# Chosen experts fetched per group by SyncE, and regrouped split products in the mixture half

## The edit

XV now uses only the two chosen experts of each sample. SyncE reads each chosen index into a register and starts two transfers for it, one of V for q, k and v (v_sel) and one of U and S (u_sel). GpSimd puts upper part and rest together again (XP, x_plain), and XV multiplies in plain F32, four samples side by side in the bank's rows. The gate is spread over a second small tile (gown). The loads and splits of the old vT for q, k and v go. V has its two F32 products behind all its split ones. In the orders OM stands beside QK or V, TC goes behind MT, the logits move to the middle of the second sub-block, and the gate's factors to the head of the fourth.

```diff
 MIXTURE_ORDER = dict(
     pe=(
-        ("OM", -1, 0), ("TC", 0, 0), ("QK", 1, 1), ("MT", 0, 2), ("XT", 2),
-        ("AV", 0, 1), ("S", 0, 2), ("QK", 1, 2), ("G", 2, 0), ("TN", 0, 1), ("OUT", 0, 0), ("M", 0, 3),
-        ("OM", -1, 1), ("TC", 0, 1), ("QK", 1, 3), ("MT", 0, 3),
-        ("AV", 0, 2), ("S", 0, 3), ("G", 2, 1), ("V", 1, 0), ("TN", 0, 2), ("OUT", 0, 1), ("M", 1, 0),
-        ("OM", -1, 2), ("TC", 0, 2), ("V", 1, 1), ("MT", 1, 0),
-        ("AV", 0, 3), ("S", 1, 0), ("G", 2, 2), ("XV", 2, 0), ("TN", 0, 3), ("OUT", 0, 2), ("M", 1, 1),
-        ("OM", -1, 3), ("TC", 0, 3), ("XV", 2, 1), ("XV", 2, 2), ("MT", 1, 1),
+        ("OM", -1, 0), ("QK", 1, 1), ("MT", 0, 2), ("TC", 0, 0), ("XT", 2),
+        ("AV", 0, 1), ("S", 0, 2), ("G", 2, 0), ("QK", 1, 2), ("TN", 0, 1), ("G", 2, 1), ("OUT", 0, 0), ("M", 0, 3),
+        ("OM", -1, 1), ("QK", 1, 3), ("MT", 0, 3), ("TC", 0, 1),
+        ("AV", 0, 2), ("S", 0, 3), ("V", 1, 0), ("TN", 0, 2), ("OUT", 0, 1), ("M", 1, 0),
+        ("OM", -1, 2), ("V", 1, 1), ("MT", 1, 0), ("TC", 0, 2),
+        ("G", 2, 2), ("AV", 0, 3), ("S", 1, 0), ("XV", 2, 0), ("XV", 2, 1), ("TN", 0, 3), ("OUT", 0, 2), ("M", 1, 1),
+        ("OM", -1, 3), ("XV", 2, 2), ("TC", 0, 3), ("MT", 1, 1),
     ),
...
     pool=(
-        ("QM", 1, 0), ("QM", 1, 1), ("KM", 1, 0), ("KM", 1, 1), ("G", 2, 1), ("LN", 3), ("HB", 1),
+        ("QM", 1, 0), ("QM", 1, 1), ("KM", 1, 0), ("XP", 2), ("KM", 1, 1), ("G", 2, 1), ("LN", 3), ("HB", 1),
     ),
...
-                        products.append((u_w[name][:, cols], xvs[tensor][:]))
+                        products.append((u_sel[g % 2][:, tensor * D + cc * 128:tensor * D + (cc + 1) * 128], xvs[tensor][:]))
...
-                        if mix:
-                            products.append((xvs[2][:, cols], u_w["v"][:]))
-                        mm = accumulate(ps[0:T, i * D:(i + 1) * D], *products)
+                        mm = accumulate(ps[0:T, i * D:(i + 1) * D], *products, first=not (mix and i), last=not mix, shared=mix)
+                    for i in range(2 if mix else 0):
+                        cols = slice((2 * n + i) * T, (2 * n + i + 1) * T)
+                        mm = accumulate(ps[0:T, i * D:(i + 1) * D], (xvs[2][:, cols], u_sel[g % 2][:, 2 * D:3 * D]), first=False, shared=True)
                     mm.then_inc(v_filled.sem, 1)
...
                 def XV(g, n):
                     ps = next_a(("XV", g, n, 0), xvs_ready, g, n)
                     if n == 0:
-                        low_ready.wait(pe, g, KC - 1)
-                    products = []
+                        x_ready.wait(pe, g, 0)
+                        v_selected.wait(pe, g, 2 * G - 1)
                     for kc in range(KC):
-                        at = (slice(None), kc)
-                        products += split_products("vT_" + PROJ[n], at, g % 2, at, True)
-                    accumulate(ps[:, 0:GT], *products).then_inc(xv_filled.sem, 1)
+                        for s in range(G):
+                            rows = v_sel[:, 2 * s:2 * s + 2].rearrange("p i (r c) -> p (i r) c", r=R)
+                            mm = nc.tensor.matmul(ps[2 * R * s:2 * R * (s + 1), 0:T],
+                                                  rows[:, :, n * KC + kc], x_plain[:, kc, s * T:(s + 1) * T],
+                                                  start=kc == 0, stop=kc == KC - 1, skip_group_check=True)
+                    mm.then_inc(xv_filled.sem, 1)
...
+                        u_selected.wait(dve, g - 1, 2 * G - 1)
                         nc.vector.max_index(topi[:], top[:], ps[0:G, 0:E]).then_inc(top_ready.sem, 1)
                     else:
                         gt_filled.wait(dve, g, 0)
-                        for i in range(4):
-                            nc.vector.tensor_scalar(cT[:, i, span(g)], ps[:, 0:G], col("svals", i), None,
-                                                    ALU.mult).then_inc(cT_ready.sem, 1)
+                        nc.vector.tensor_scalar(cT[:, 3, span(g)], ps[:, 0:G], col("svals", 3), None,
+                                                ALU.mult).then_inc(cT_ready.sem, 1)
+                        u_selected.wait(dve, g, 2 * G - 1)
+                        xvs_ready.wait(dve, g - 1, 2)
+                        for i in range(3):
+                            nc.vector.tensor_scalar(w_sel[:, i], ps[:, G:2 * G], u_sel[g % 2][:, 3 * D + i:3 * D + i + 1],
+                                                    None, ALU.mult).then_inc(cT_ready.sem, 1)
...
+                    chained(9, nc.gpsimd.tensor_tensor(
+                        gown[:], gval[:].unsqueeze(1).unsqueeze(3).broadcast_to([G, G, 2, R]),
+                        ident[0:G, 0:G].unsqueeze(2).unsqueeze(3).broadcast_to([G, G, 2, R]), ALU.mult))
+
+                def XP(g):
+                    low_ready.wait(pool, g, KC - 1)
+                    xv_filled.wait(pool, g - 1, 2)
+                    nc.gpsimd.tensor_tensor(x_plain[:], xnT[g % 2][:].bitcast(F32), xnT_low[g % 2][:].bitcast(F32), ALU.add
+                                            ).then_inc(x_ready.sem, 1)
...
+                def select(g):
+                    top_ready.wait(sp, g, 1)
+                    xv_filled.wait(sp, g - 1, 2)
+                    v_filled.wait(sp, g - 2, 1)
+                    for s in range(G):
+                        for i in range(2):
+                            chosen = sp.value_load(topi[s:s + 1, i:i + 1], min_val=0, max_val=E - 1)
+                            at = slice((2 * s + i) * R, (2 * s + i + 1) * R)
+                            sp.dma_start(v_sel[:, 2 * s + i], A["v_sel"][chosen]).then_inc(v_selected.sem, 16)
+                            sp.dma_start(u_sel[g % 2][at], A["u_sel"][chosen]).then_inc(u_selected.sem, 16)
+
+                for g in range(NG, NG + 3):
+                    select(g)
                 for g in range(NG, LAST):
+                    if g + 3 <= LAST:
+                        select(g + 3)
                     res_ready.wait(sp, g, G - 1)
```

More of the change, by code:

```diff
@@ L50 @@
 NCOLS = 22
-MIXES, RESTS = 8, 7
+MIXES, RESTS = 5, 4
+SEL = G * 2 * R
+VSEL, USEL = 3 * KC * R, 3 * D + 3
 ROWS = ("bproj", "g2", "b2", "ob")
@@ L98 @@
 LINEAR_ONLY = ("ET", "EX", "TS", "TE", "GA", "OUT")
-MIXTURE_ONLY = ("HB", "G", "XV", "M", "MT", "MX", "KM", "OV", "OM")
+MIXTURE_ONLY = ("HB", "XP", "G", "XV", "M", "MT", "MX", "KM", "OV", "OM")
 FIRST_ORDER = dict(
@@ L197 @@
     pe=(
[L198 to L201, removed]
+        ("AV", 0, 0), ("S", 0, 1), ("OV", -1), ("QK", 1, 0), ("TN", 0, 0), ("M", 0, 2), ("OM", -1, 0), ("QK", 1, 1),
+        ("MT", 0, 2), ("TC", 0, 0),
+        ("AV", 0, 1), ("S", 0, 2), ("QK", 1, 2), ("TN", 0, 1), ("M", 0, 3), ("OM", -1, 1), ("QK", 1, 3), ("MT", 0, 3),
+        ("TC", 0, 1),
         ("AV", 0, 2), ("S", 0, 3), ("TN", 0, 2), ("V", 1, 0), ("M", 1, 0), ("OM", -1, 2), ("TC", 0, 2), ("MT", 1, 0),
@@ L306, in layer_event @@
             return LayerEvent(sem(f"{name}_lin"), sem(f"{name}_mix"), per_group)
-        hid, ident, upper, lower, plain, u_w = (k[n] for n in ("hid", "ident", "upper", "lower", "plain", "uT"))
+        hid, ident, upper, lower, plain, v_sel = (k[n] for n in ("hid", "ident", "upper", "lower", "plain", "v_sel"))
         wraw, wg, xvo_high, xvo_low, gwide, cT = (
@@ L324, in network @@
         two = sb("two", [128, PCH, 2])
[L325 to L328, removed]
+        with ExitStack() as first:
+            wsum, ybias, yt, *z = (first.enter_context(nc.sbuf_tensor(name, [128, D], F32))
+                                   for name in ("wsum", "ybias", "yt", "z0", "z1"))
+        x_plain = sb("x_plain", [128, KC, GT])
+        w_sel = sb("w_sel", [128, 3, G])
+        gown = sb("gown", [G, G, 2, R])
+        sb("z_rest", [128, 5 * D - KC * GT - 3 * G - SEL])
+        u_sel = [sb(f"u_sel{p}", [SEL, USEL]) for p in range(2)]
         pstat = sb("pstat", [128, BLOCKS, 2, 6])
@@ L443, in network @@
         h1_ready, lg_filled = mixture_event("h1_ready"), mixture_event("lg_filled")
-        top_ready, gate = mixture_event("top_ready", 2), mixture_event("gate", 9)
+        top_ready, gate = mixture_event("top_ready", 2), mixture_event("gate", 10)
         gexp_ready = mixture_event("gexp_ready")
@@ L454, in network @@
         mpart = mixture_event("mpart", 2 * G)
+        v_selected, u_selected = mixture_event("v_selected", 2 * G, 16), mixture_event("u_selected", 2 * G, 16)
+        x_ready = mixture_event("x_ready")
         w_loaded, cols_loaded, rows_loaded = sem("w_loaded"), sem("cols_loaded"), sem("rows_loaded")
@@ L535, in split_products, with accumulate @@
                     return list(pairs) if weights_stay else [(b, a) for a, b in pairs]
-                def accumulate(ps, *products, first=True, last=True):
+                def accumulate(ps, *products, first=True, last=True, shared=False):
                     for n, (lhsT, rhs) in enumerate(products):
                         mm = nc.tensor.matmul(ps, lhsT, rhs, start=first and n == 0,
```

(50 more changed lines are left out.)

## The computation

```python
pooled = hidden_states.mean(axis=1)
logits = relu(pooled @ gw1.T + gb1) @ gw2.T + gb2
top_vals, top_idx = top_k(logits, 2)                 # 2 of E = 8 experts per sample
gates = softmax(top_vals, axis=-1)
def _svd_moe(x, Wm, U, S, V, b, idx, gates):         # for q, k, v and o
    main = einsum('bsd,od->bso', x, Wm)
    Ug, Sg, Vg = U[idx], S[idx], V[idx]
    xv = einsum('bsd,bkrd->bksr', x, Vg)             # D = 256 to R = 16 for each chosen expert
    xvs = xv * Sg[:, :, None, :]
    eo = einsum('bksr,bkor->bkso', xvs, Ug)
    return main + einsum('bkso,bk->bso', eo, gates) + b
```

## Baseline

| What | Value |
|---|---|
| Median of three runs | 597.33 us (596.63 to 597.36) |
| Profiled execution: time, span | 597.8 us, 595.5 us |
| TensorE busy (matmul) | 561.8 us, 94% |
| VectorE, ScalarE, GpSimd busy | 418.3, 259.7, 242.5 us |
| TensorE's share of the chain that ended last | 81% |
| First and last xvs write of the mixture | 239.0 and 525.4 us |

### One profiled run, no edit

One profiled execution on the slowest core, in us unless ns is written; L12 is line 12 of the kernel. 1 busy time (PEld: TensorE's weight loads), 2 busy tenths in 40 slices (PEclk: granted clock), 3 DMA queues, 4 the chain that ended last, 5 costly groups with the idle time before them and its releaser, 6 DMA issues.

```text
span 595.5 us, 14579 instructions
## 1 busy us (share of the span) xinstructions
PE 561.8 (94%) x6022; PEld 440.8 (74%) x6022; DVE 418.3 (70%) x1045; ACT 259.7 (44%) x511; POOL 242.5 (41%) x278
## 2 busy tenths in 40 slices
PE   5789999999999999899999999999999999999797
PEld 2577677888877877677677787787787877877576
DVE  7778899888887787558566666486576666474664
ACT  2354445365464553422644444535435344424242
POOL 5375437234171442255443452533334425516000
PEclk9879999999999999999999999999999999999999
DMA  8340622000000000000000001000010010010012
GB/s 305 103 160 2 195 96 73 1 12 10 1 12 1 2 1 1 2 1 2 2 2 2 2 1 32 2 13 21 2 34 1 1 34 1 1 32 2 2 34 63
DMA packets 10605, 18.81 MB, mean 32 GB/s; under 512 B 1902, under 2 KB 7966, under 8 KB 10541
## 3 DMA queue, kind: packets, MB, share of 16 engines
q1 hardware_dynamic: 9819, 17.80, 8.8%
q0 software_dynamic: 672, 0.05, 0.3%
q10 hardware_dynamic: 50, 0.04, 0.0%
HBM read 12.94 MB, written 3.74 MB: 28 GB/s over the span
## 4 chain that ended last, share of the span: by engine, by line
PE 81%; DVE 13%; ACT 2%; DMA 1%; issue 1%; SPq 0%; POOL 0%; DVEq 0%
PE psA L540 36%; PE psS L596 14%; PE psO L675 9%; PE psO L540 8%; PE psN L686 4%; DVE mtop L973 3%; PE psN L696 3%; PE psS L614 2%; DVE probs L965 2%; PE psA L550 2%; PE psA L630 1%; ACT q_full L820 1%; DMA hid<-z 1%; DMA wraw<-in_w_proj 1%; DVE ctxt L1032 1%
## 5 line engine op out<-in xcount | busy, mean ns | idle before, releaser
L1252 POOL TENSOR_SCALAR q_half<-q_full,parity 128x456 f32<-128x456 f32 x62 | 89.5, 1454 | 105.4 <-ACT q_full L820 90.2
L973 DVE TENSOR_REDUCE mtop<-psS 114x8 f32<-114x912 f32 x64 | 67.9, 1103 | 10.9 <-PE psS L596 10.7
L965 DVE TENSOR_TENSOR probs<-psS,mask 114x912 f32<-114x912 f32 x64 | 67.7, 1100 | 8.3 <-PE psS L596 8.2
L854 ACT ACTIVATE avT<-psO 128x456 f32<-128x456 f32 x64 | 35.2, 551 | 78.1 <-PE psO L675 78.1
L840 ACT ACTIVATE probs<-psS 114x912 f32<-114x912 f32 x64 | 56.1, 929 | 21.1 <-PE psS L596 21.1
L596 PE MATMUL psS<-q_half,k_full 32*114 32x228 f32 x1024 | 64.2, 361 | 1.0 <-DVE probs L965 0.7
L675 PE MATMUL psO<-probs,v_ext 114*32 114x114 f32 x2048 | 63.2, 264 | 0.0
L1252 POOL TENSOR_SCALAR k_half<-k_full,parity 128x456 f32<-128x456 f32 x32 | 45.2, 1423 | 41.3 <-ACT k_full L820 41.3
L675 PEld LDWEIGHTS psO<-probs,v_ext 114*32 114x32 f32 x2048 | 47.5, 110 | 16.2 <-issue 12.5
L596 PEld LDWEIGHTS psS<-q_half,k_full 32*114 32x114 f32 x1024 | 46.2, 172 | 7.5 <-issue 4.0
L1244 POOL TENSOR_TENSOR rstd<-ve,nhalf 114x4 f32<-114x4 f32 x16 | 16.8, 1053 | 77.3 <-DVE mneg L952 67.1
(11 more groups left out here) (258 smaller groups left out, 1392.6 us busy)
## 6 DMA issues: line engine op xcount, KB each, us to landing
xin<-in_xin SPq DMA_DIRECT2D x9, 896.0 KB, 6.2
out<-hid SPq DMA_DIRECT2D x7, 308.0 KB
hid<-z SPq DMA_DIRECT2D x9, 128.0 KB, 2.6
out<-hid SPq DMA_DIRECT2D x7, 144.0 KB
wraw<-in_w_proj SPq DMA_DIRECT2D x2, 384.0 KB, 3.7
rows<-in_rows SPq DMA_DIRECT2D x1, 512.0 KB, 6.3
gath<-in_coeff,idx POOLq DMA_INDIRECT x20, 3.6
out<-hid SPq DMA_DIRECT2D x4, 77.0 KB
```

What stands on the lines that cost most here:

```text
L854: nc.scalar.activation(avT[:].rearrange("p g t -> p (g t)"), psO[:, 0:GT], ACT.Copy).then_inc(avT_ready.sem, 1)
L965: nc.vector.tensor_tensor(of_pair(probs[s % 2], p), pair(p), mask[:].unsqueeze(1).unsqueeze(1).broadcast_to([T, 2, SLOTS, T]), ALU.mult).t ...
L973: nc.vector.tensor_reduce(mtop[s][:, 2 * p:2 * p + 2], pair(p), AX.X, ALU.max).then_inc(max_done.sem, 1)
L1252: ins = nc.gpsimd.tensor_scalar(half[tensor][g % 2][:, cc, par], full[tensor][g % 2][:, cc], parity[:, par:par + 1], None, ALU.mult)
```

## On the chip

The edit cost 3.2% of the run time.

The changed kernel takes 616.24 us, median of four runs (614.66 to 617.19), against 597.09 us before: ratio 1.0317, 95% interval 1.0304 to 1.033. It is slower by 19 us. The profiled execution after has a span of 613.9 us.

A forecast was written before the change was run, and what follows sets the result against it. TensorE was taken to bound the mixture half. XV's 20 us, V's 3 and the switches' 2 to 3 made about 25 us saved, less 5 for exposed waits: 577 us from 597, range 566 to 597.

The forecast's parts named there:

- GpSimd's addition lies beside TensorE's work: Mixture half: GpSimd's addition for x_plain and its one more gate step run beside TensorE's work; no time charged.
- TensorE sets the pace, so what it is spared is gained: Mixture half: TensorE, busy 39.20 of 40 us, sets the time, which changes by what it is spared unless waits open.
- the 0.5 forecast: XV on TensorE: eight products take about 0.5 us instead of 1.36, sparing 20 us for eight groups.
- The 5 us taken off for waits laid bare: Whole kernel: 5 us of the saving deducted for waits the shorter schedule exposes, the gate being wanted earlier.
- V's regrouped products, 3 us: V on TensorE: two F32 products at the end save 0.2 us in each of sixteen, 3 us.
- the switches saved by setting OM beside QK or V: TensorE's step order: OM beside QK and V saves a switch some twenty times, 2 to 3 us.
- The fetch, named as the strongest way to the other side: SyncE: over 2 us per read with two issues, experts some 6 us late each group, about 620 us; slower given 0.19.

## Looking back

### Why the prediction was wrong

It forecast 577 us from 597; the kernel took 616.24. **The main cause of the 19 us is the new addition on GpSimd (x_plain, the tokens' upper and lower parts put together again). It runs at the moment when VectorE casts the row maxima for mrow, and the cast then takes 1.98 to 2.02 us instead of 0.18, in six turns.** TensorE's transpose of mrow waits for it, and in the third mixture turn the clock fell behind that wait. With that one step moved later on GpSimd the changed kernel took 604.03 us, 12.2 less; the same addition alone, put into the kernel before, cost 7.9 us (605.01).

- **"GpSimd's addition lies beside TensorE's work", put at nothing: the step that failed.** GpSimd had time to spare (17.40 us busy of 40), but its free time was not free for VectorE. Six casts in the changed kernel met the addition, and the one shown ended 0.03 us behind it; six in the kernel before with the addition put in lasted 1.63 to 1.65 us in the same way. The Trainium skill, "SBUF — State Buffer", section "Who interferes with whom", says that VectorE and GpSimd share a pair of ports as an exclusive lock, that a cast can take it when its operands meet certain conditions, and that whoever starts second is blocked for the whole instruction. The trace agrees for this cast in its times, as the addition began 0.16 us earlier and the cast ended 0.03 us behind its end; no run shows which ports the cast used. For the subtraction behind it the block was shorter than the whole instruction: begun 0.08 us into GpSimd's next instruction (the first of k_half, 1.42 us long), it took 0.58 us instead of 0.18 and ended 0.76 us before that instruction did. The trace of the kernel before had the pattern once: a cast of mrow begun under a GpSimd subtraction of two weight tiles took 0.43 us and ended as that did:

```profile
278.63 0.74 POOL L1343 TENSOR_TENSOR vT_o_lower<-vT_o,vT_o_upper 128x256 fp32r<-128x256 f32 x1
278.97 0.43 DVE L977 CAST mrow<-mtop 114x16 fp32r<-114x16 f32 x1
```

- **"TensorE sets the pace, so what it is spared is gained": failed as well.** The saving was real: an XV fell from 1.36 to 0.56 us, near the 0.5 forecast, and TensorE was busy 2.2 us less in the fourth sub-block when all steps kept their old places. But XV lies in the sub-block in which VectorE was busy 8.40 of 9.37 us. With the addition out of the way, fixed experts fetched early and the old order, that sub-block took 9.36 us, TensorE waiting 0.74 us for ScalarE's probs and 1.58 us for VectorE's xvs. The kernel took 596.88 us, no different from before (0.9973 to 1.0018). In the new order the same two repairs gave 598.22 us. The average over 40 us (VectorE busy 25.56) hid it: in the kernel before VectorE was busy 7.25, 6.22, 5.00 and 8.40 us in the four sub-blocks of a turn. That VectorE's chain sets this length is read from the waits; no run made it shorter. The 5 us taken off for waits laid bare was too little: in that kernel TensorE waited 12.8 us for xvs over the whole run, against 1.9 before.

- **V's regrouped products, 3 us: nothing.** The 0.47 us of a split product behind a plain one was read as a price. From V's first product to the next step's first it is 2.37 us before (384.59 to 386.96) and 2.37 us after (441.31 to 443.68); the longer record only overlaps its neighbours. That the switches saved by setting OM beside QK and V bring 2 to 3 us (twenty at the 0.2 us read for V would be 4) was not tested by itself; the kernel in the new order, with the addition moved and the fetch early, was no faster than in the old.

- **The fetch, named as the strongest way to the other side.** It was to cost over 2 us of SyncE for an expert, come 6 us late in every group and give about 620 us. The total came close to that for another reason. One expert takes 1.68 and 1.63 us (434.82 to 436.50 and 436.50 to 438.13 from issue to issue), eight take 13 us and the landing 1.9 us, and only the first mixture turn was caught. There TensorE stood ready for XV 10.2 us behind the first issue (225.84 to 236.04), while in a settled turn XV starts 16.9 us behind it (434.82 to 451.75). TensorE waited 3.69 us in that first turn, and from 239 to 246 us its granted clock was 0.55 on average, half speed for most of the stretch. With fixed experts, fetched early without reading an index, that turn fell from 34.6 to 29.6 us; where the addition had already been moved, this took the whole from 604.03 to 598.22 us.

So of 19 us about 12 are the cast under the addition, with the waits and the one fall of the clock that went with it, and 6 the late first fetch with the clock's fall behind it (616.24 to 604.03 to 598.22); the rest is within the measurement. The 2.2 us that TensorE is spared in each turn's fourth sub-block left the median where it was.

### What to carry to other kernels

Before work goes to an engine with time to spare, look at what its neighbour does in those microseconds: an addition of two tiles on GpSimd made a 0.18 us cast on VectorE take 2 us, and moving it by one step gave 12 us back. Ask of a saving whether the engine that gains it is alone near its limit in that stretch, with windows as short as the dependency chain (here a sub-block of 9 us) and not with the page's average. A step's cost is the distance from its start to the next one's; a record that is longer than its neighbours need not be a price.

### What the runs showed of the hardware that was not expected

Not every meeting of the two engines cost the same. In the changed kernel a subtraction of two SBUF tiles on VectorE, begun 0.08 us into GpSimd's k_half (438.00 on), took 0.58 us instead of 0.18 and ended 0.76 us ahead of its first instruction (1.42 us long). In the kernel with XP moved, casts under gsel (4 partitions of 8 numbers) took 0.18 us as ever.

In the changed kernel TensorE's clock fell to its lower level, 1.2 GHz of 2.4, four times, each time behind a wait: after the 3.69 us above, and for part of the stretches from 282 to 287, 306 to 311 and 326 to 331 us (0.66 on average in each), where waits of 2.19, 2.76 and 2.01 us ended at 282.24, 306.49 and 326.76. In the settled turns of the changed kernel, whose longest wait is 1.68 us, the clock stayed at 1.00. In the profile with fixed experts one wait of 1.68 us had such a fall behind it, so no sharp border can be read from these runs.
